# Rotated q and k of the first attention unit added inside transposes; two head copies moved ahead of a root

### Which function is being tuned?

```python
# layer 0: grouped attention, 16 heads, 4 key/value heads, head size 128
q = q * cos + _rotate_half(q) * sin
k = k * cos + _rotate_half(k) * sin
q = q * xscale
k = k * (1.0 / xscale)
...
scores = jnp.einsum('bhqd,bhkd->bhqk', q, k) / scale
...
# layer 1: per-head spectra, normalised
qf = jnp.fft.fft(q, axis=-1)
kvf = jnp.fft.fft(kv, axis=-1)
qf = _l2_normalize_complex(qf)
kvf = _l2_normalize_complex(kvf)
kvf = jnp.cumsum(kvf, axis=1)
qv = qf * kvf
values_hat = jnp.fft.ifft(qv, axis=-1).real.astype(x.dtype)
```

### What was edited?

In the first attention, unit 0 no longer has its rotated products added by VectorE. `turn_qk(0)` transposes `rc` and `rs` of each head into the same place in PSUM, the second accumulating onto the first: ten transposes in place of five. VectorE's two adds, and the wait between the products and an add, are gone, and the second product goes to `rs` in SBUF. ScalarE copies the first half of the turned x (`x_hi(0)`) ahead of the first two weight splits, not behind them. In the second attention, ScalarE's `fill(0)` (the copies of heads 6 and 7) stands between the squares and the root of the second sequence, not behind that root.

```diff
         def turn_qk(m):
-            if m == 0:
-                pe.wait_ge(first_roped, 1)
...
+            if m == 0:
+                for h in range(REP + 1):
+                    dst = ps_t[:, h * P:(h + 1) * P] if h < REP else ps_s[0][:, 0:HD]
+                    pe.wait_ge(first_roped, 1) if h < REP else pe.wait_ge(rope_mul, 1)
+                    for part in (rc, rs):
+                        last = pe.matmul(dst, part[:, h * HD:(h + 1) * HD], ident[:, :], is_transpose=True,
+                                         start=part is rc, stop=part is rs)
+                last.then_inc(tq_done, 1)
+                return
...
+        x_hi(0)
         first_half(0, GQ)
         first_half(GQ, GC)
-        x_hi(0)
         second_half(0, GQ, q_hi)
...
             if m == 1:
-                dve.wait_ge(first_roped, 1)
+                dve.wait_ge(tq_done, 1)
...
         dve.wait_ge(first_q_done, 1)
-        core.settle(dve, rotate(0, *queries(0), rotated=ps_y[:, :]))
-        dve.tensor_tensor(qk[:, 0:GQ], rc[:, 0:GQ], ps_y[:, :], ALU.add)
+        rotate(0, *queries(0)).then_inc(first_roped, 1)
         dve.wait_ge(proj_done, 1)
-        first_key = ps_s[1][:, REP * S - HD:REP * S]
-        rotate(0, *keys(0), rotated=first_key).then_inc(rope_mul, 1)
-        dve.wait_ge(rope_mul, 1)
-        dve.tensor_tensor(qk[:, GQ:GQ + HD], rc[:, GQ:GQ + HD], first_key, ALU.add).then_inc(first_roped, 1)
+        rotate(0, *keys(0)).then_inc(rope_mul, 1)
         take_values(0)
         take_projected(1)
...
             act.activation(sq[:, b, :].rearrange("p (a h f) -> p a h f", a=2, h=H1),
                            ps_qk[b][:, :].rearrange("p (a f h) -> p a h f", a=2, h=H1), ACT.Square).then_inc(sq_done, 1)
+            if b == 1:
+                fill(0)
             act.wait_ge(norm2_done, b + 1)
             act.activation(root[:, b, :], norm2[:, b, :], ACT.Sqrt).then_inc(root_done, 1)
-        for i in range(B + 1):
+        for i in range(1, B + 1):
             fill(i)
```

More of the change, by code:

```diff
@@ L913, in keys, with rotate @@
             return GQ, 1, ps_kv[m][:, 0:HD], rope[:, 2, :], rope[:, 3, :]
-        def rotate(m, o, w, src, cos, sin, rotated=None):
+        def rotate(m, o, w, src, cos, sin):
             halves = [P, w, 2, HD // 2]
@@ L925, in rotate @@
             dve.tensor_tensor(heads(rc[:, o:o + w * HD]), heads(src), table(cos), ALU.mult)
-            if rotated is None:
-                rotated = rs[:, o:o + w * HD]
-            return dve.tensor_tensor(heads(rotated), heads(src)[:, :, ::-1, :], table(sin), ALU.mult)
+            return dve.tensor_tensor(heads(rs[:, o:o + w * HD]), heads(src)[:, :, ::-1, :], table(sin), ALU.mult)
         def take_values(m):
```

### What does the profiler show before the change?

The page is one execution under the profiler, slowest core; times in us unless marked ns, Lnnn a source line. Parts: engine busy times, 40 slices in busy tenths (PEclk is TensorE's granted clock), DMA queues, the critical chain, the costliest instruction groups (busy, mean ns, idle before and its releaser), DMA issues.

```text
span 218.4 us, 4504 instructions; the slowest of 8 cores (215.9 to 218.4 us)
## 1 busy us (share of the span) xinstructions
PE 205.6 (94%) x1519; PEld 190.1 (87%) x1519; DVE 156.7 (72%) x385; ACT 124.6 (57%) x303; POOL 137.2 (63%) x137
## 2 busy tenths in 40 slices
PE   8889987999899899999899999999989999999994
PEld 8777776999788599899899999999478789999994
DVE  2555956788878589566999998776284866677565
ACT  2465838758675342464857587677743218776431
POOL 1456978679389799593998879876305730865300
PEclk9999999999999999999999999999999999999999
DMA  5990499980880079016174555666400004170001
GB/s 107 251 303 36 159 252 302 313 235 14 231 305 6 5 256 373 7 47 245 50 242 144 161 211 183 182 200 223 150 1 0 3 0 147 50 238 3 0 5 48
DMA packets 13670, 31.03 MB, mean 142 GB/s; under 512 B 2256, under 2 KB 6736, under 8 KB 13264
## 3 DMA queue, kind: packets, MB, share of 16 engines
q1 hardware_dynamic: 13504, 29.04, 42.9%
q0 software_dynamic: 144, 1.70, 2.1%
HBM read 30.48 MB, written 0.26 MB: 141 GB/s over the span
## 4 chain that ended last, share of the span: by engine, by line
PE 73%; DVE 9%; DMA 5%; POOL 5%; issue 3%; ACT 3%; DVEq 0%; POOLq 0%; ACTq 0%
PE bank L108 16%; PE bank L109 16%; PE bank L110 16%; DMA a_wo_raw<-in_L_attn_Wo 3%; PE bank L387 3%; PE bank L389 3%; PE bank L388 3%; PE bank L659 2%; PE bank L168 2%; PE bank L482 2%; DMA x<-in_x 2%; PE bank L1286 1%; PE bank L271 1%; POOL in_l L124 1%; PE bank L649 1%
## 5 line engine op out<-in xcount | busy, mean ns | idle before, releaser
L124 POOL TENSOR_TENSOR in_l<-in_raw,in_h 128x512 fp32r<-128x512 f32 x26 | 34.7, 1336 | 27.6 <-ACT in_h L120 15.6
L108 PE MATMUL bank<-f_xT_h,in_h 128*128 128x256 f32 (+1 forms) x164 | 46.3, 282 | 0.0
L109 PE MATMUL bank<-f_xT_l,in_h 128*128 128x256 f32 (+1 forms) x164 | 46.2, 282 | 0.0
L110 PE MATMUL bank<-f_xT_h,in_l 128*128 128x256 f32 (+1 forms) x164 | 46.1, 281 | 0.0
L124 POOL TENSOR_TENSOR out_l<-out_raw,out_h 128x512 fp32r<-128x512 f32 x21 | 28.0, 1334 | 8.0 <-ACT out_h L120 8.0
L110 PEld LDWEIGHTS bank<-f_xT_h,in_l 128*128 128x128 f32 (+1 forms) x164 | 30.8, 188 | 0.0
L108 PEld LDWEIGHTS bank<-f_xT_h,in_h 128*128 128x128 f32 (+1 forms) x164 | 30.8, 188 | 0.0
L109 PEld LDWEIGHTS bank<-f_xT_l,in_h 128*128 128x128 f32 (+1 forms) x164 | 30.7, 187 | 0.0
L120 ACT ACTIVATE in_h<-in_raw 128x1024 fp32r<-128x1024 f32 x21 | 22.1, 1055 | 2.8 <-DMA out_raw<-in_L_out 2.8
L108 PE MATMUL bank<-out_h,f_h_h 128*128 128x256 f32 (+1 forms) x82 | 23.4, 285 | 0.3 <-issue 0.3
L120 ACT ACTIVATE f_h_h<-bank 128x256 fp32r<-128x256 f32 (+1 forms) x41 | 15.7, 383 | 12.8 <-DVE bank L1464 12.0
(11 more groups left out here) (212 smaller groups left out, 584.2 us busy)
## 6 DMA issues: line engine op xcount, KB each, us to landing
in_raw<-in_L_in SPq DMA_DIRECT2D x21, 512.0 KB, 3.6
out_raw<-in_L_out SPq DMA_DIRECT2D x21, 256.0 KB, 4.0
taps_sb<-in_taps SPq DMA_DIRECT2D x2, 2048.0 KB, 12.7
a_wo_raw<-in_L_attn_Wo SPq DMA_DIRECT2D x4, 512.0 KB, 8.0
picked<-in_pick POOLq DMA_DIRECT2D x1, 1664.0 KB, 13.7
a_w_raw<-in_L_attn_W SPq DMA_DIRECT2D x4, 384.0 KB, 7.8
a_w_raw<-in_L_attn_W SPq DMA_DIRECT2D x2, 768.0 KB, 6.7
x<-in_x SPq DMA_DIRECT2D x1, 256.0 KB, 3.4
```

Of the source, the lines that this page charges most:

```text
L108: pe.matmul(out, lh, rh, start=start, stop=False, **more)
L109: pe.matmul(out, lh, rl, start=False, stop=False, **more)
L110: return pe.matmul(out, ll, rh, start=False, stop=stop, **more)
L124: return eng.tensor_tensor(dst, src, hi.bitcast(F32), ALU.subtract)
```

### How fast was the old version?

| | before |
|---|---|
| time, median of 2 runs | 220.5 us (220.44 to 220.55) |
| profiled execution, its time | 220.31 us |
| span of its slowest core | 218.4 us |
| PE busy | 205.6 us, 94% |
| DVE busy | 156.7 us, 72% |
| ACT busy | 124.6 us, 57% |
| POOL busy | 137.2 us, 63% |
| chain that ended last, by engine | PE 73%, DVE 9%, DMA 5%, POOL 5%, issue 3%, ACT 3% |

### What did the forecast say?

PE, busy 94% of the span, was taken as the bound, so its removed waits should reach the end. Leading unit 0.5 plus second attention 0.6 gave 1.1 us, 220.5 to 219.4 us; range 218.7 to 220.3 us.

### Faster or slower?

The kernel needs nearly the same time, 0.37% less.

The changed kernel took 219.55 us (median of 43 runs) where the kernel before took 220.36 us (42 runs): a ratio of 0.9963, 95% interval 0.9948 to 0.9978, or 0.8 us less (0.5 to 1.15). In a second comparison with the kernel before the ratio was 0.9953 (0.9918 to 0.9988).

A forecast was written before the change was run, and what follows sets the result against it.

The forecast's parts named there:

- Turning in the leading unit: Leading unit, first attention: PE's 0.8 us wait for VectorE's adds goes, five more transposes cost 0.55 less 0.2; 0.5 us net.
- the start-up that was taken off: Leading unit: about 0.2 us of start-up no longer exposed, taken off the 0.55 us for five more transposes.
- The gain lasts through the units behind: Units behind the leading one follow in a chain, including the output weights' buffer release, so the 0.5 us should last.
- The copy of x: ScalarE at the start: the copy moved ahead may delay the weights' split 0.1 us, during PE's filler matmuls; counted 0.
- Head copies ahead of the root: Second attention, second norm: PE's 0.46 us wait for ScalarE's head copy goes, with some start-up; 0.6 us.
- The sum: Both places together: 0.5 + 0.6 = 1.1 us, from 220.5 to 219.4 us.
- The way to the other side: Loads absorb both gains and the late weight split holds up PE's first product on the slowest core; about 220.9 us.

### Why was the prediction right?

The prediction said 219.4 us, 1.1 us less; measured were 219.55 us and 0.8 us less (0.5 to 1.15), and in a second comparison a ratio of 0.9953, 1.0 us less (0.3 to 1.8). The main cause is that two waits of TensorE went, each on every core: first rotation to first scores fell from 5.24 to 4.76 us, and the second attention, from its first product to the add of its output, from 12.39 to 11.70 us. With either attention's edit alone the trace shows that attention's stretch shortened and the other as before. Point by point:

- *Turning in the leading unit, 0.5 us net.* PE was to lose its wait for VectorE's adds and to pay with five more transposes. Measured 0.48. The net was right, but both terms in it were too small. The wait that goes was put at 0.8 us, because PE was read as free when the row of its last query product ends, at 13.54 + 0.39 = 13.93 us. It was free sooner: rows of such products back to back are 0.39 us long but stand 0.23 us apart, and in the changed kernel the first transpose starts 0.23 us behind the start of that product. From the first rotation to the first transpose it went from 2.81 to 1.83 us on core 6, 0.98 us. The price was put at 0.55 us less 0.2 us of start-up; the turning went from 15.28 - 14.76 = 0.52 to 14.31 - 13.30 = 1.01 us, 0.49 us. No run shows the start-up that was taken off. The two slips, 0.18 us in the wait and 0.14 us in the price, nearly cancel; that the net came out is luck.
- *The gain lasts through the units behind.* It does. From first scores to the second norm an undisturbed core takes 53.94 us in both kernels, and the output weights' load, counted from the first rotation, is issued about 0.5 us earlier with the rest.
- *The copy of x, 0.* It was to cost nothing, since PE would still be busy with filler (products whose results nothing uses) when the weights are split. That reason held only for the core that was read, on which ten filler products took 2.34 us; on core 6 of the changed kernel they took 1.28 us, and PE has left the filler and waits for x:

```profile
7.45 0.38 ACT L120 ACTIVATE a_xT_h<-bank 128x256 fp32r<-128x256 f32 x1 [5.43 <-PE bank L271]
...
7.79 1.71 ACT L120 ACTIVATE a_w_h<-a_w_raw 128x512 fp32r<-128x512 f32 x3
...
9.07 0.41 DVE L124 TENSOR_TENSOR a_xT_l<-bank,a_xT_h 128x256 fp32r<-128x256 f32 x1
...
9.58 0.47 PE L108 MATMUL bank<-a_w_h,a_xT_h 128*128 128x512 f32 x1 [0.79 <-DVE a_xT_l L124]
```

  PE waits 0.79 us, until VectorE has the low part of x (9.07 + 0.41). VectorE makes the weights' low part first, so that step starts 9.07 - 7.79 = 1.28 us behind the start of the weights' split with the copy ahead. In the changed kernel with the copy put back behind the split it is 8.61 - 7.34 = 1.27 us. So where the weights land after x is turned, the move is worth nothing: the order on VectorE sets that wait. Where they land earlier, it costs. On core 7 of the changed kernel they have landed at 5.30 us and are split only behind the copy. On core 7 of the kernel before, in the run with the output weights loaded early, the copy stands behind, and the split doesn't wait for x:

```profile
7.30 0.38 ACT L120 ACTIVATE a_xT_h<-bank 128x256 fp32r<-128x256 f32 x1 [5.28 <-PE bank L271]
...
7.59 0.93 ACT L120 ACTIVATE a_w_h<-a_w_raw 128x512 fp32r<-128x512 f32 x2
...
9.37 0.47 PE L108 MATMUL bank<-a_w_h,a_xT_h 128*128 128x512 f32 x1 [0.72 <-DVE a_xT_l L124]
```

```profile
6.23 0.94 ACT L120 ACTIVATE a_w_h<-a_w_raw 128x512 fp32r<-128x512 f32 x2 [4.21 <-DMA a_w_raw<-in_L_attn_W]
...
7.60 0.39 ACT L120 ACTIVATE a_xT_h<-bank 128x256 fp32r<-128x256 f32 x1 [0.43 <-PE bank L271]
...
8.69 0.48 PE L108 MATMUL bank<-a_w_h,a_xT_h 128*128 128x512 f32 x1
```

  From the copy of x to PE's first product it is 9.37 - 7.30 = 2.07 us with the copy ahead and 8.69 - 7.60 = 1.09 us with it behind. Little of that is left at the first rotation (11.34 against 11.22 us on these two cores), and in the time no loss is seen.
- *Head copies ahead of the root, 0.6 us.* PE was to lose its wait of 0.46 us for the first of two copies, and some start-up with it. Measured 0.69 on every core. The bracket of 0.46 us counts from the end of a row and so is too small, as above: from the start of the products ahead of the head to the head's first it went from 161.62 - 160.50 = 1.12 to 158.52 - 158.02 = 0.50 us, 0.62 us. And the head's second step starts 161.92 - 161.62 = 0.30 us behind its first after a wait, 158.74 - 158.52 = 0.22 us without one. That is the start-up, 0.08 us.
- *The sum.* 0.48 + 0.69 = 1.17 us on each core against a predicted 1.1, and 0.8 us measured in the time, with an interval that ends just short of 1.17. The time is that of the slowest of eight cores, and what makes a core the slowest wasn't in the prediction: a load of output weights, which lands late on about half the cores and costs them 0.6 to 1.5 us, and on one core 4.07 us, with TensorE's clock at its lower level for a while. With that load issued earlier in both kernels, the cores lie within 0.8 us and the change brings 218.69 - 217.55 = 1.14 us.
- *The way to the other side: both gains absorbed by loads, and the late weight split holding up PE's first product on the slowest core, at 220.9 us.* The first is not seen on the whole: counted from the first rotation, ScalarE splits the late block at 19.6 us in the kernels with the old turning (mean of eight late cores) and at 19.1 us in those with the new one (nine), so it moves along; a tenth core, the one that lost 4.07 us, is at 20.5 us. The second is there in part: on cores 0, 3 and 7 of the changed kernel the weights have landed by 5.3 to 5.9 us and are split at 7.6 to 7.8 us, but the first rotation of these cores (11.34 to 11.51 us) is no later than the others'.

What the time lacks, 1.17 - 0.8 or some 0.4 us, lies in executions with a core at a granted clock of about 0.992, as far as the clocks on record tell. Of the 42 executions of the changed kernel in its first comparison, 19 had such a core and took 220.37 us (median), the other 23 took 219.12 us. In the second comparison 4 of 11 had one, with 219.83 us against 218.72 us for the other 7. The kernel before took 219.89 us there in its 15 executions with every core above 0.992: like against like the change brings 219.89 - 218.72 = 1.17 us, the sum of the two stages, though from few executions.

What stays open is whether the changed kernel meets the lower clock more often. In its first comparison 25 of 336 cores were at 0.992; the clocks of the kernel before are not on record there, in later runs it had 7 of 328, and where both stand side by side it is 4 of 88 against 5 of 176. With the first attention's edits alone no core of 72 had it. Nor is one place behind it: core 7 of the changed kernel lost its clock behind the late load, core 3 of the kernel before at the start, with 0.57 from 8 to 12 us behind a wait of 2.06 us for the normalised x.

### What carries over to other kernels?

A stage that is cut by a fixed time on every core shows that in the trace to 0.02 us, long before the time of the slowest core does; so measure the stage on all cores, and then ask what picks the slowest. A copy that frees a bank belongs ahead of a wait on another engine in program order, if it is ready by then. And the end of a row is not when the engine is free again: for products back to back take the distance between starts (0.23 us here, in rows of 0.39 us).

### What did the runs show that was not expected?

One 512 KB load, of the second block of output weights, decided which core was the slowest. Where it was early, ScalarE split it 3.6 to 3.9 us after its issue, as soon as it came to it; where it was late, it took 6.6 to 7.3 us (kernel before). Late were cores 1, 3, 4 and 6 there; with the second attention's edit alone 0, 3, 5 and 7; with the first attention's alone 0, 3, 5 and 7 again. In these three it is one core of each neighbouring pair. With both edits it is less clean: in one trace cores 0, 3 and 7 took 7.1 to 8.3 us and cores 4 and 6 took 5.9 and 5.2 us, in another cores 4 and 5, a pair, took 5.5 us each. In no trace were both of a pair over 6 us. The Trainium skill, in HBM Reference, section Specifications (TRN2), says that the two cores of a domain, a pair, share its bandwidth. The pairs agree with that, though no core needs another's data; that sharing is the cause was not shown by a run of its own.

TensorE's granted clock fell to its lower level, 1.2 GHz, behind the 2.27 us wait on core 7 of the changed kernel. The Trainium skill, in TensorE: Matmul & The Clock Gate, section HAM oscillation — how this bites in real kernels, tells of matmuls that run at the lower clock behind a wait for a DMA. This trace agrees, with 0.80, 0.50 and 0.84 in the stretches from 34 to 40 us behind the wait, which ScalarE's own wait for the load had caused.

Transposes that add onto one another in PSUM cost what the same number of plain ones cost: ten took 1.01 us, from the first start to the next product's, where five had taken 0.52 us.
